# Layer 1's token convolutions as 64-row and 32-row tiles per output phase, worked through by two directions at a time

### What does this kernel compute?

```python
def _ss2d(x, in_w, conv_w, conv_b, xproj_w, dt_w, dt_b, A_log, D, nrm_g, nrm_b, out_w):
    N, C, H, W = x.shape                      # C = 32, after a norm over channels
    L = H * W
    di = in_w.shape[1] // 2                   # 64
    xf = x.reshape(N, L, C)                   # a plain reshape: a token is 32 neighbouring pixels
    xp = xf @ in_w
    xi, z = jnp.split(xp, 2, axis=-1)
    xc = jnp.transpose(xi, (0, 2, 1)).reshape(N, di, H, W)
    xc = lax.conv_general_dilated(xc, conv_w, (1, 1), ((1, 1), (1, 1)), ..., feature_group_count=di)
    xc = jax.nn.silu(xc + conv_b[None, :, None, None])
    xc = jnp.transpose(xc.reshape(N, di, L), (0, 2, 1))
    xs = xc @ xproj_w
    Bs, Cs = jnp.split(xs, 2, axis=-1)
    dt = jax.nn.softplus(Bs @ dt_w + dt_b)
    y = dt * jnp.sum(Bs * Cs, axis=-1, keepdims=True) + xc * D
    y = y * jax.nn.silu(z)
    y = _ln(y, nrm_g, nrm_b)
    y = y @ out_w
    return jnp.transpose(y, (0, 2, 1)).reshape(N, C, H, W)
...
xs = jnp.concatenate([x, jnp.flip(x, axis=(2, 3)), jnp.flip(x, axis=(3,)), jnp.flip(x, axis=(2,))], axis=0)
...
agg = (o1 + jnp.flip(o2, axis=(2, 3)) + jnp.flip(o3, axis=(3,)) + jnp.flip(o4, axis=(2,))) / 4.0
```

### What does the change do?

The weights of the convolution become three blocks of 64 columns per kernel row. An output phase reads two phases that lie together in one half of the partitions, through a 64 x 64 product with block LOW or HIGH, and one more phase alone in a quarter, through a 32 x 64 product with block LONE, read one column to the left or right where it crosses a column group. Both accumulate in the same bank. The copy `x2_tok`, its DMA and the 25th column are gone; every tile has 288 columns. Odd directions have their two output phases in swapped halves. The order of directions changes, and the steps now are groups of two directions with both kinds. The gates come first as before, also with swapped halves in odd directions, then the paired products of a direction, then the lone products of both directions of the group. Slots, the order of the waits and the place of the table loads change with it.

```diff
@@ -47,14 +47,14 @@
 TOK = 32
 JT = C * PIX // (C * TOK)
 DIRS = 4
-FLIP_H = (False, True, False, True)
-FLIP_W = (False, True, True, False)
+FLIP_H = (False, True, True, False)
+FLIP_W = (False, False, True, True)
 KINDS = 2
 XR = HH + 2
 XP = G + 1
 SEEN = (HH + 1) * G
-WIDE = (G, G + 1)
-COLS = tuple(HH * w for w in WIDE)
+
+LOW, HIGH, LONE = range(3)
 EPS_A, EPS_B, EPS_NORM = 1e-6, 1e-5, 1e-12
 BIAS_ROWS = TILES * 2 * TAPS * TAPS + 1
...
@@ -90,9 +90,25 @@
     return at, n
-def token_phase(kind, ph):
-
-    return (1 + ph) if kind == 0 else (3, 0)[ph]
+def token_phase(d, kind, part):
+
+    return ((1, 2), (3, 0))[kind][part ^ d % 2]
+
+
+def paired(phase):
+
+    return slice(2 * C * (phase // 2), 2 * C * (phase // 2 + 1)), LOW if phase % 2 else HIGH
+
+
+def alone(phase):
+
+    quarter = (phase + 1) % R if phase % 2 else (phase - 1) % R
+    return slice(C * quarter, C * (quarter + 1)), {3: 1, 0: -1}.get(phase, 0)
+
+
+def lone_tap(quarter):
+
+    return 0 if quarter % 2 else TAPS - 1
...
@@ -125,11 +141,9 @@
         x2s, xprod, xn = (sb(n, [P, PIX]) for n in ("x2s", "xprod", "xn"))
         z_plain, z_down = sb("z_plain", [P, PIX]), sb("z_down", [P, PIX])
         d_plain, d_down = sb("d_plain", [P, PIX]), sb("d_down", [P, PIX])
-        x1_tok, x2_tok = (sb(n, [P, DIRS, XR, XP]) for n in ("x1_tok", "x2_tok"))
-        wide = max(COLS)
-        PAIRS = KINDS * DIRS // 2
-        xc, zs, dt, yb, sqs = (sb(n, [P, PAIRS, 2, wide]) for n in ("xc", "zs", "dt", "yb", "sqs"))
-        bs, bc = sb("bs", [P, KINDS, wide]), sb("bc", [P, KINDS, wide])
+        x_tok = sb("x_tok", [P, DIRS * XR * XP + 2])
+        xc, zs, dt, yb, sqs = (sb(n, [P, DIRS, KINDS, HALF]) for n in ("xc", "zs", "dt", "yb", "sqs"))
+        bs, bc = sb("bs", [P, DIRS // 2, HALF]), sb("bc", [P, DIRS // 2, HALF])
         rsd, od = sb("rsd", [P, DIRS, HALF]), sb("od", [P, DIRS, HALF])
         x1 = sb("x1", [P, HALF])
         sq2, rs2, tn2, fin = sb("sq2", [P, HALF]), sb("rs2", [P, HALF]), sb("tn2", [P, HALF]), sb("fin", [P, HALF])
...
-        def slot(s, q):
-
-            return ps[:, 2 * s:2 * s + 2, 0:COLS[q // 2]]
-
-        def pair(q):
-
-            return q // 2, (2 * (q % 2), 2 * (q % 2) + 1)
-
-        def window(x4, kind, d, kh):
-
-            if kind == 0:
-                return x4[:, d, kh:kh + HH, 1:]
-            return x4[:, d].rearrange("p h w -> p (h w)")[:, XP * kh:XP * (kh + HH)]
-
-        def window_of_phase(d, kind, col):
-
-            if kind == 0:
-                return x1_tok[Q4[col], d, 1:1 + HH, 1:]
-            first = XP + (1 if col == 0 else 0)
-            return x1_tok[Q4[col], d].rearrange("p h w -> p (h w)")[:, first:first + HH * XP]
-
-        def tokens_in(x4, d):
+        def slot(s):
+
+            return ps[:, 2 * s:2 * s + 2, 0:HALF]
+
+        def part_rows(h):
+
+            return slice(DI * h, DI * (h + 1))
+
+        def window(d, kh, shift=0):
+
+            first = XR * XP * d + XP * kh + 1 + shift
+            return grid(x_tok[:, first:first + HH * XP], XP)[:, :, 0:G]
+
+        def tokens_in(d):
             first = 0 if FLIP_H[d] else 1
-            return x4[:, d, first:first + HH + 1, 1:1 + G]
+            return grid(x_tok[:, XR * XP * d:XR * XP * (d + 1)], XP)[:, first:first + HH + 1, 1:1 + G]
...
@@ -218,9 +220,10 @@
         X1_BANK = 2
         TURN_BANK = (4, 5, 6, 7)
         LN_N1, LN_N2, LN_1 = range(3)
-        STATE_BANKS = (0, 1)
-
-        VARL_BANKS, OUT_BANKS = ((2, 3), (6, 7)), ((4, 5), (0, 1))
+        SLOT = (0, 2, 3, 1)
+        STATE_SLOTS, STEP_SLOTS, SUM_SLOTS, CENTRE_SLOTS = (0, 3), ((2, 0), (1, 0)), ((2, 0), (2, 3)), (2, 1, 2, 0)
...
@@ -279,16 +281,6 @@
                 sp.dma_start(held[n][:], packs[n]).then_inc(loaded[n], 16)
-            sp.wait_ge(zeroed, ZEROED)
-            n = DIRS // 2 * XR * XP
-            src, dst = (t[:].rearrange("p d h w -> p (d h w)") for t in (x1_tok, x2_tok))
-            for i in range(2):
-                sp.wait_ge(even_ready, i + 1)
-                sp.wait_ge(odd_ready, i + 1)
-                sp.dma_start(dst[P // 2:, n * i:n * (i + 1)], src[P // 2:, n * i:n * (i + 1)]).then_inc(x2_loaded[i], 16)
-
-                last = n * (i + 1) - i
-                sp.dma_start(dst[0:P // 2, n * i:last], src[0:P // 2, n * i + 1:last + 1]).then_inc(x2_loaded[i], 16)
...
@@ -437,27 +429,28 @@
             def turn_tokens(d, n):
-                c = 1 - n if d > 1 else n
-                channels = grid((d_down if d > 1 else d_plain)[:], JT)
+                plain = FLIP_H[d] == FLIP_W[d]
+                c = n if plain else 1 - n
+                channels = grid((d_plain if plain else d_down)[:], JT)
                 channels = channels[:, C // 2 - 1:C] if FLIP_H[d] else channels[:, 0:C // 2 + 1]
                 place = slice(JT // 2 * c, JT // 2 * (c + 1))
                 to = grid(ps[:, TURN_BANK[d], 0:(C // 2 + 1) * JT], JT)
-                if d in (1, 2):
+                if FLIP_W[d]:
                     to = to[:, :, ::-1]
-                mm(to[:, :, place], part("turn_back" if d in (1, 2) else "turn"), channels[:, :, place],
+                mm(to[:, :, place], part("turn_back" if FLIP_W[d] else "turn"), channels[:, :, place],
                    start=True, stop=True).then_inc(turned[d], 1)
             pe.wait_ge(dp_ready, 1)
             turn_tokens(0, 0)
-            turn_tokens(1, 0)
+            turn_tokens(2, 0)
             pe.wait_ge(dp_ready, 2)
             turn_tokens(0, 1)
+            pe.wait_ge(dd_ready, 1)
+            turn_tokens(1, 0)
+            pe.wait_ge(dd_ready, 2)
             turn_tokens(1, 1)
-            pe.wait_ge(dd_ready, 1)
-            turn_tokens(2, 0)
+            turn_tokens(2, 1)
             turn_tokens(3, 0)
-            pe.wait_ge(dd_ready, 2)
-            turn_tokens(2, 1)
             turn_tokens(3, 1)
...
@@ -465,137 +458,138 @@
                 pe.wait_ge(odd_ready if d % 2 else even_ready, d // 2 + 1)
-            def convolve_tokens(q, i, sl):
-                kind, dirs = pair(q)
+            def gates(g):
+
+                for d in (2 * g, 2 * g + 1):
+                    for kind in range(KINDS):
+                        for h in range(2):
+                            rows = Q4[token_phase(d, kind, h)]
+                            last = mm(bank(2 * SLOT[d] + kind, HALF, part_rows(h)), part("w_z")[rows], window(d, 1)[rows], start=True, stop=True)
+                    last.then_inc(z_ready, 1)
+
+            def convolve_paired(d, taps=range(TAPS)):
+
+                for k in taps:
+                    for kind in range(KINDS):
+                        for h in range(2):
+                            rows, block = paired(token_phase(d, kind, h))
+                            mm(bank(2 * SLOT[d] + kind, HALF, part_rows(h)), w_conv[rows, k, block], window(d, k)[rows], start=(k == 0), stop=False)
+
+            def convolve_alone(g):
+
                 for k in range(TAPS):
-                    last = mm(bank(2 * sl + i, COLS[kind]), w_conv[:, kind, k], window(x2_tok if kind else x1_tok, kind, dirs[i], k),
-                              start=(k == 0), stop=(k == TAPS - 1))
-                if i:
-                    last.then_inc(conv_ready, 1)
-
-            def gates(dirs, slots):
-
-                for i, d in enumerate(dirs):
-                    for kind in range(KINDS):
-                        for ph in range(2):
-                            col = token_phase(kind, ph)
-                            last = mm(bank(2 * slots[kind] + i, COLS[kind], slice(DI * ph, DI * (ph + 1))), part("w_z")[Q4[col]],
-                                      window_of_phase(d, kind, col), start=True, stop=True)
-                last.then_inc(z_ready, 1)
-
-            def states(kind):
-
-                for b, name, signal in ((STATE_BANKS[0], "w_B", b_in), (STATE_BANKS[1], "w_C", c_in)):
-                    for d in range(DIRS):
-                        last = mm(bank(b, COLS[kind], Q4[d]), part(name), xc[:, 2 * kind + d // 2, d % 2, 0:COLS[kind]], start=True, stop=True)
+                    for d in (2 * g, 2 * g + 1):
+                        for kind in range(KINDS):
+                            for h in range(2):
+                                rows, shift = alone(token_phase(d, kind, h))
+                                last = mm(bank(2 * SLOT[d] + kind, HALF, part_rows(h)), w_conv[rows, k, LONE], window(d, k, shift)[rows],
+                                          start=False, stop=(k == TAPS - 1))
+                        if k == TAPS - 1:
+                            last.then_inc(conv_ready, 1)
+
+            def states(g):
+
+                for i, name, signal in ((0, "w_B", b_in), (1, "w_C", c_in)):
+                    for t in range(R):
+                        last = mm(bank(2 * STATE_SLOTS[g] + i, HALF, Q4[t]), part(name), xc[:, 2 * g + t // 2, t % 2], start=True, stop=True)
                     last.then_inc(signal, 1)
```

(297 more changed lines are left out.)

21 lines of the change are left out of this document (9 added, 12 removed).

### What did one profiled run look like?

How to read it: one execution, slowest core, us unless ns; L and a number is a source line. 1 busy time by engine, 2 the same in 40 slices (tenths; PEclk the granted TensorE clock), 3 DMA queues, 4 the chain that set the end, 5 groups by cost and what they waited for, 6 DMA issues and landing times.

```text
span 80.9 us, 1432 instructions; the slowest of 8 cores (79.7 to 80.9 us)
## 1 busy us (share of the span) xinstructions
PE 71.7 (89%) x572; PEld 47.6 (59%) x572; DVE 37.5 (46%) x101; ACT 44.8 (55%) x76; POOL 7.1 (9%) x16
## 2 busy tenths in 40 slices
PE   4996999986998779989999999999999899998740
PEld 4764888532685437646986777365753544675510
DVE  4400419047388314318970030648958892374230
ACT  6003793236966584467838333659168687603950
POOL 7000830760000000000000000000000000000000
PEclk9999999999999999999999999999999999999999
DMA  0979996000000000000009300000000000000002
GB/s 17 132 190 312 318 310 238 30 0 0 0 0 8 4 0 0 0 0 0 0 5 245 104 0 0 0 0 0 0 0 0 0 0 0 8 0 0 0 0 73
DMA packets 1574, 4.04 MB, mean 50 GB/s; under 512 B 336, under 2 KB 592, under 8 KB 1568
## 3 DMA queue, kind: packets, MB, share of 16 engines
q1 hardware_dynamic: 1568, 3.95, 17.7%
HBM read 3.11 MB, written 0.15 MB: 40 GB/s over the span
## 4 chain that ended last, share of the span: by engine, by line
PE 67%; ACT 12%; DMA 7%; DVE 6%; issue 3%; ACTq 1%; SPq 0%; DVEq 0%
PE ps L471 16%; DMA pack_x_sb<-pack_x 7%; PE ps L304 5%; PE ps L348 5%; PE ps L508 4%; PE ps L308 4%; PE ps L583 4%; PE ps L496 3%; PE ps L447 3%; PE ps L482 3%; PE ps L604 2%; PE ps L401 2%; PE ps L333 2%; PE ps L490 2%; ACT L771 2%
## 5 line engine op out<-in xcount | busy, mean ns | idle before, releaser
L471 PE MATMUL ps<-x_tok,pack_d_sb 128*128 128x288 f32 (+1 forms) x48 | 12.9, 422 | 0.0
L471 PEld LDWEIGHTS ps<-x_tok,pack_d_sb 128*128 128x128 f32 x48 | 8.8, 189 | 3.9 <-issue 1.2
L304 PE MATMUL ps<-idle 128*128 128x128 f32 x58 | 9.1, 306 | 1.0 <-DVE idle L788 1.0
L304 PEld LDWEIGHTS ps<-idle 128*128 128x128 f32 x58 | 8.4, 215 | 1.5 <-DVE idle L788 1.0
L950 DVE SCALAR_TENSOR_TENSOR yb<-xc,pack_c_sb,zs 128x576 f32<-128x576 f32 (+1 forms) x4 | 3.4, 838 | 7.8 <-ACT xc L718 7.8
L718 ACT ACTIVATE xc<-ps,pack_c_sb 128x576 f32<-128x576 f32 (+1 forms) x4 | 3.0, 761 | 6.3 <-PE ps L471 6.3
L348 PE MATMUL ps<-xa,pack_q_sb 128*32 128x288 f32 x48 | 6.5, 407 | 0.0
L348 PE MATMUL ps<-xb,pack_q_sb 128*32 128x288 f32 x48 | 6.4, 407 | 0.0
L308 PE MATMUL ps<-sq,mean 128*128 128x288 f32 x12 | 3.8, 427 | 0.8 <-ACT sq L694 0.6
L508 PE MATMUL ps<-yb,pack_d_sb 128*128 128x288 f32 (+1 forms) x12 | 3.6, 425 | 0.4 <-ACT dt L726 0.3
L726 ACT ACTIVATE dt<-ps,pack_c_sb 128x576 f32<-128x576 f32 (+1 forms) x4 | 2.8, 757 | 1.9 <-PE ps L496 1.9
(11 more groups left out here) (196 smaller groups left out, 138.0 us busy)
## 6 DMA issues: line engine op xcount, KB each, us to landing
pack_r_sb<-pack_r SPq DMA_DIRECT2D x1, 966.5 KB, 10.4
pack_d_sb<-pack_d SPq DMA_DIRECT2D x1, 640.0 KB, 11.6
x_tok<-x_tok SPq DMA_DIRECT2D x3, 169.0 KB, 2.9
pack_q_sb<-pack_q SPq DMA_DIRECT2D x1, 408.0 KB, 7.1
pack_c_sb<-pack_c SPq DMA_DIRECT2D x1, 373.5 KB, 12.0
pack_b_sb<-pack_b SPq DMA_DIRECT2D x1, 330.0 KB, 6.2
pack_x_sb<-pack_x SPq DMA_DIRECT2D x1, 288.0 KB, 5.3
x_tok<-x_tok SPq DMA_DIRECT2D x1, 168.8 KB, 3.0
```

What stands on the lines that cost most here:

```text
L304: mm(ps[:, b, 0:P], idle[:], idle[:], start=True, stop=True)
L471: last = mm(bank(2 * sl + i, COLS[kind]), w_conv[:, kind, k], window(x2_tok if kind else x1_tok, kind, dirs[i], k), start=(k == 0), stop=( ...
```

### How long did it take before?

| what | value |
|---|---|
| time, median of 3 runs | 82.99 us (82.76 to 83.0) |
| span of the profiled execution, slowest core | 80.9 us (other cores 79.7 to 80.9) |
| TensorE busy | 71.7 us, 89% of the span |
| TensorE weight loads | 47.6 us |
| VectorE / ScalarE / GpSimd busy | 37.5 / 44.8 / 7.1 us |
| granted TensorE clock | 0.990 to 1.000 over the cores |
| chain that ended last | TensorE 67%, ScalarE 12%, DMA 7%, VectorE 6% |

### What did the forecast say?

TensorE's products were taken to set the time. Convolutions 3.1, gates 1.1 and the 25th column 0.4 us gave 4.6 us less; new waits gave back 1.1, net 3.5 us less: 79.5 us, range 77.9 to 81.2.

### Did it help?

Change in run time: -3.4%.

The kernel after takes 80.08 us (median of 4 runs, 79.81 to 81.39) against 83.0 us before. One of the four runs of each kernel was slow, 81.39 and 84.14 us, and the ratio goes by the others. It is 0.9663, 95% interval 0.9621 to 0.9705: 2.8 us less, 2.4 to 3.1 us. The forecast was 79.5 us.

What follows compares the result with a forecast made beforehand.

Steps and rivals of the forecast that it cites:

- What bounds the kernel: From 41.59 to 71.03 us, where the change acts, TensorE's products set the time, with hardly any idle time before them.
- Price of the convolutions: Convolution products: 12 paired sets at 0.51 us and 6 lone sets at 0.58 us, 9.6 us, 3.1 us less.
- Gates on eight tiles: Gate products use eight tiles instead of four, so their 2.26 us should halve, 1.1 us less.
- The 25th column and the copy: Dropping the column takes about 0.4 us from the other products; the DMA copy, off the chain, is worth nothing.
- The new waits: Step product, sum product and second half's states wait longer as a group's two directions come ready together; 1.1 us given back.
- The sum product: In a group, it waits for two softplus calls (1.37 us) behind only two taps; part of the 1.1 us given back.
- the second states: Second half's states wait for two silu calls of 1.37 us size behind one pair of centre products; part of 1.1 us.
- The first step product: In a group, the step product waits for the second state product (0.46 us); part of the 1.1 us given back.
- The table loads: The table loads of 1.28 us still fit behind TensorE's work.
- the other products' columns: Dropping the 25th column of each row takes about 0.4 us from products other than convolutions and gates.
- The danger that was named: 64-row products of the row halves take turns, paired sets go from 6.1 to 12.2 us, near 85.6 us; slower 0.08.

### Why was the prediction right, and where its steps were off?

The main cause of the measured gain of 2.8 us (83.0 to 80.08 us) is that small products on different tiles of TensorE's array run side by side. With the change kept whole but the convolutions done by full 128 x 128 products in the same places, the kernel took 82.09 us: the tiles of the convolutions are worth 2.1 us of the 2.8. That it is the tiles and not the size of the products was shown by leaving every product as it is and only not swapping the output halves of odd directions, so that eight products share four tiles. This kernel took 84.74 us, and each stage of lone products, the 32 x 64 ones, grew from 1.64 to 3.07 us. Two smaller gains come on top, of 0.7 us each: the gates on eight tiles, and the dropped 25th column. The later turning of the tokens and new waits take some back.

- **What bounds the kernel: right.** TensorE was busy in 9.91 of the 10 us from 50 to 60 us before the change, and taking work from it shortened the kernel.
- **Price of the convolutions: right within 0.2 us.** Forecast were 9.6 us instead of 12.7: twelve sets of four 64-row products at 0.51 us and six sets of eight 32-row ones at 0.58 us. The trace has 9.8 us. The Trainium skill, "TensorEngine Tiling (Array Packing)", section "Tiling Modes", lists four independent tiles of 64 x 64 and eight of 32 x 64; the trace agrees, with 0.55 us for eight products whose records are 0.41 us each. The gain lies wholly in the lone part. Six paired sets took 3.15 us, and six full products in their place 3.15 us too. The second half of the full products, 2.91 us for six, became three lone sets of 1.64 us.
- **Gates on eight tiles: right in kind, too high in size.** 1.1 us less was forecast; the gates went from 2.26 to 1.42 us, 0.84 us, or 0.75 us with the 0.09 us of issue behind them. They were priced as an exact half, 0.56 us a set, but the two sets took 0.67 and 0.75 us. A first set behind products of another shape costs more than the next one of its row, and the second set came late: VectorE's copy of the last tokens, which it reads, ended at 42.65 us, 0.57 us after the first gates began. With only the gates put back on four tiles the kernel took 80.50 us, 0.7 us more by the ratios.
- **The 25th column and the copy: right.** The copy by DMA alone out of the kernel before changed nothing (ratio 0.9998, 0.9975 to 1.0021). The copy and the column together out gave 0.7 us; the forecast had this in two places, about 0.5 us in the price of the convolutions and 0.4 us for the other products. The trace of that kernel has 0.5 us for each of the two.
- **The order of turning: the step that was missed.** The diff reorders the directions, so that direction 1 now comes from the upside-down array, which VectorE transposes last. The prediction counted nothing for it. TensorE waited twice 0.24 us for these transposes; the turning of the tokens took 2.82 instead of 2.31 us, and the gates began at 42.08 instead of 41.59 us. With directions 0 and 1 both taken from the plain array the turning took 2.31 us again and the kernel 79.64 us. The intervals of the two times overlap, so the size is shown by the trace, 0.5 us, rather than by the times.
- **The new waits: right in kind, partly wrong in place.** 1.1 us were forecast. TensorE's idle time from 50 to 72 us grew from 0.61 to 1.45 us, by 0.84 us. The sum product waits 0.36 us for two softplus calls and the second states wait 0.20 us for silu, as said. The first step product was expected to wait, idle, for VectorE's product of the two states, 0.46 us. It does start only when that product is there, at 51.75 us behind its end at 51.70 us, but one paired set fills the time (0.65 us), and TensorE has no gap. Waits of 0.19 us for VectorE's state copy and 0.29 us for the second group's softplus took its place. The table loads stayed off the chain of waits in layer 1, as said.

The terms as measured are 2.9 us less for the convolutions, 0.75 for the gates and 0.5 for the other products' columns, and 0.5 more for the turning and 0.84 for waits: 2.8 us less, the measured gain. The forecast was 3.5 us. It gained too much by the turning (0.5), the gates (0.35) and the convolutions (0.2). Some of this was made good by chance, since the waits had been put 0.3 us too high and the other products' columns 0.1 us too low. The danger that was named, that 64-row products of the two row halves take turns and double their sets to about 1 us each, did not occur: such a set took 0.53 us.

### What carries over to other kernels?

Count matmuls on a tiled array by sets of products on different tiles, and put a new set wherever a tile is used a second time. Here a further set in a row of its like cost 0.485 us at 288 columns of float32, and a set behind products of another shape 0.65 us, so it pays to keep sets of one shape together. Choosing which output half an operand goes to, so that neighbouring products fall on different tiles, was worth 4.8 us here at no cost in work. When TensorE gets faster, look at once for the activations that used to hide behind it, and follow any reordering of inputs back to who produces the first one last.

### What did the runs show of the hardware that was not expected?

- Splitting a full product into four 64 x 64 quarters that run together neither gained nor cost much: 3.15 us for six either way. The price does not depend on the number of small products either. In the convolutions the first set behind products of another shape cost about 0.65 us and every further one about 0.485 us, whether the set is one full product, four quarters or eight 32 x 64 products. One paired set took 0.65 us and three 1.62 us. Three sets of eight took 1.64 us, and six turns on four tiles, with the halves unswapped, 3.07 us. Full products took 0.68 us for one and 3.11 us for six; six behind others of their own shape took 2.91 us.
- So each change of shape ahead of the convolutions cost 0.17 to 0.24 us here, and the changed convolutions, in six stretches instead of three, have more of them. The Trainium skill, "TensorEngine Tiling (Array Packing)", section "Tiling Modes", says that a change of the tiling mode drains TensorE; the trace agrees, with 0.65 us against 0.485 us. A full product between other shapes paid it too (0.68 us), so it is the change that costs and not the small shape. No run removes a change of mode by itself, so what happens inside TensorE in that time stays open.
- The two products of a paired set that write one PSUM bank read different row halves of the array, and they still overlap: four products, two in each of two banks, took 0.53 us, with records of 0.41 us each. They write different partitions of the bank.
